# Weight loads of two 128-row blocks each on one queue, and x in four loads instead of sixteen

### Which function is being tuned?

```python
q = (x @ Wq.T).reshape(B, S, 16, 128)
k = (x @ Wk.T).reshape(B, S, 16, 128)
v = (x @ Wv.T).reshape(B, S, 16, 128)
scores = einsum('bshd,bsgd->bshg', q, k) / sqrt(128)
out = einsum('bshg,bsgd->bshd', softmax(scores), v).reshape(B, S, 2048)
x = layernorm(x + out @ Wo.T)
result = x @ base_w.T + base_b
gate = top-2 of softmax(x @ router_w.T + router_b), renormalised   # 8 experts
mid = einsum('nd,edr->ner', x, lora_A) * gate                      # rank 16
x = layernorm(x + result + 2 * einsum('ner,erd->nd', mid, lora_B))
```

### Which lines change?

The three buffers of 256 KB become two pairs of 512 KB: one fixed pair, and 1,024 columns of the idle buffer instead of 512. One transfer on SyncE's queue fills a pair with two successive row blocks; the two steps that use them wait for the same semaphore. GpSimd's queue carries no weights any more. A pair is asked for when both its halves have been used. For Wo the second pair lies where the operands of the first two score groups were, so its first load waits for the second group in place of the first. x comes in four transfers of 1 MB instead of sixteen of 256 KB.

```diff
-        wrawB = [sbuf("wraw0", [128, 512]), sbuf("wraw1", [128, 512])]
+        wrawD = sbuf("wrawD", [128, 1024])
...
-            wbuf_sem = {0: "wa", 1: "wb", 2: "wc"}
-            wbuf_free = {0: ("pe", 0), 1: ("pe", 0), 2: ("pe", 0)}
+            wbuf_sem = {0: "wa", 1: "wb"}
+            wbuf_free = {0: ("pe", 0), 1: ("pe", 0), 2: ("pe", 0), 3: ("pe", 0)}
...
-                        wri = wcount[0] % 3
+                        wri = wcount[0] % 4
                         wcount[0] += 1
-                        wr_ap = wrawB[wri][:] if wri < 2 else w2ap
-                        wsem = wbuf_sem[wri]
-                        fs, fv = wbuf_free[wri]
-                        dw = [(fs, fv)]
-                        if wri == 2 and not s2_used[0]:
-                            dw += list(w2wait)
-                            s2_used[0] = True
-                        dq = "gpsimd" if wri == 1 else "sync"
-                        emit(dq, lambda e, kc=kc, oc0=oc0, wr_ap=wr_ap:
-                             e.dma_start(out=wr_ap,
-                                         in_=wsrc(kc, oc0, 4)),
-                             waits=dw, inc=wsem, by=16)
+                        pair = wrawD if wri < 2 else w2ap
+                        wsem = wbuf_sem[wri // 2]
+                        if wri % 2 == 0:
+                            dw = [wbuf_free[wri], wbuf_free[wri + 1]]
+                            if wri == 2 and not s2_used[0]:
+                                dw += list(w2wait)
+                                s2_used[0] = True
+                            emit("sync", lambda e, kc=kc, oc0=oc0, pair=pair:
+                                 e.dma_start(
+                                     out=pair.rearrange("p (c e) -> p c e", c=2),
+                                     in_=wsrc(kc, oc0, 4, nkc=2)
+                                     .rearrange("(c p) e -> p c e", p=128)),
+                                 waits=dw, inc=wsem, by=16)
                         wready = cnt[wsem]
+                        wr_ap = pair[:, (wri % 2) * 512:(wri % 2) * 512 + 512]
...
-                def f(kc, oc0, noc):
-                    return dram_w[kc * 128:(kc + 1) * 128,
+                def f(kc, oc0, noc, nkc=1):
+                    return dram_w[kc * 128:(kc + nkc) * 128,
                                   oc0 * 128:(oc0 + noc) * 128]
...
-                for kc in range(KC):
+                for kc in range(0, KC, 4):
                     emit("sync", lambda e, kc=kc:
-                         e.dma_start(out=xT[:, kc * T:(kc + 1) * T],
-                                     in_=d_xT[kc * 128:(kc + 1) * 128,
-                                              t0:t0 + T]),
+                         e.dma_start(
+                             out=xT[:, kc * T:(kc + 4) * T]
+                             .rearrange("p (c t) -> p c t", c=4),
+                             in_=d_xT[kc * 128:(kc + 4) * 128, t0:t0 + T]
+                             .rearrange("(c p) t -> p c t", p=128)),
                          waits=([x_free[0]] if kc == 0 else ()), inc="lx", by=16)
...
                 stream_gemm(w_slice(d_wo), avrhs, wo_evac,
                             rhs_wait=[("dv", att_dv)],
-                            w2ap=bufA[:, 0:512],
-                            w2wait=[("pe", score0_pe[0])])
+                            w2ap=bufA[:, 0:1024],
+                            w2wait=[("pe", score1_pe[0])])
```

More of the change, by code:

```diff
@@ L324, in program @@
                 stream_gemm(w_slice(d_wq), xrhs, mk_evac(bufA, bufA_guard),
-                            rhs_wait=xw, w2ap=bufB[:, 0:512],
+                            rhs_wait=xw, w2ap=bufB[:, 0:1024],
                             w2wait=([("pe", cnt["pe"])] if tile else []))
                 stream_gemm(w_slice(d_wk), xrhs, mk_evac(bufB, bufB_guard),
-                            rhs_wait=xw, w2ap=avT[:, 0:512],
+                            rhs_wait=xw, w2ap=avT[:, 0:1024],
                             w2wait=([("st", cnt["st"]), ("su", cnt["su"])]
@@ L333, in program @@
                 stream_gemm(w_slice(d_wv), xrhs, mk_evac(bufC, bufC_guard),
-                            rhs_wait=xw, w2ap=avT[:, 0:512])
+                            rhs_wait=xw, w2ap=avT[:, 0:1024])
                 v_dv = cnt["dv"]
@@ L343, in program @@
                 score0_pe = [0]
+                score1_pe = [0]
                 exp_m = {}; nrm_m = {}; bdt_m = {}; vgt_m = {}
@@ L362, in program @@
                             score0_pe[0] = lastm
+                        if g == min(1, NSG - 1):
+                            score1_pe[0] = lastm
                         exp_m[g] = emit("scalar", lambda e, i=i:
@@ L764, in program @@
                             bias_wait=bias_wait_l, mid_cb=base_mid,
-                            w2ap=bufA[:, 0:512])
+                            w2ap=bufA[:, 0:1024])
                 x2_dv = cnt["dv"]
```

### What did one profiled run look like?

The page is one execution under the profiler, slowest core; times in us unless marked ns, Lnnn a source line. Parts: engine busy times, 40 slices in busy tenths (PEclk is TensorE's granted clock), DMA queues, the critical chain, the costliest instruction groups (busy, mean ns, idle before and its releaser), DMA issues.

```text
span 2462.9 us, 33346 instructions; the slowest of 8 cores (2455.2 to 2462.9 us)
## 1 busy us (share of the span) xinstructions
PE 2193.2 (89%) x9040; PEld 1594.2 (65%) x9040; DVE 1195.7 (49%) x2144; ACT 852.7 (35%) x1568; POOL 127.0 (5%) x235
## 2 busy tenths in 40 slices
PE   5998999899989977899789999989998999779995
PEld 4666666666777653566566666666667667536663
DVE  2544444454554454344445544454446454534444
ACT  2333333333443331233343333333334333313333
POOL 0000000000000000000000000000000000000000
PEclk9999999999999998899989999999999999889997
DMA  4222222222112210222332222222220222012221
GB/s 133 82 86 73 86 83 85 78 78 86 36 53 86 85 53 18 86 77 82 125 129 86 81 77 84 85 79 84 82 84 17 74 82 90 31 52 78 82 82 77
DMA packets 85970, 191.27 MB, mean 78 GB/s; under 512 B 11136, under 2 KB 11552, under 8 KB 84512
## 3 DMA queue, kind: packets, MB, share of 16 engines
q1 hardware_dynamic: 66544, 120.55, 15.4%
q0 software_dynamic: 19248, 68.58, 8.6%
HBM read 180.70 MB, written 8.39 MB: 77 GB/s over the span
## 4 chain that ended last, share of the span: by engine, by line
PE 83%; DVE 6%; issue 5%; ACT 2%; DMA 1%; SPq 0%; DVEq 0%; ACTq 0%; POOL 0%; POOLq 0%
PE pb L234 29%; PE pb L241 23%; PE pb L250 22%; DVE xsp L211 1%; PE pb L710 1%; PE pb L510 1%; PE pb L651 1%; PE pb L357 1%; PE pb L407 1%; PE pb L748 1%; PE pb L391 1%; PE pb L598 1%; DVE wlo L202 1%; ACT pb L539 1%; ACT xsp L208 1%
## 5 line engine op out<-in xcount | busy, mean ns | idle before, releaser
L234 PE MATMUL pb<-xsp,whi 128*128 128x512 f32 x2560 | 758.3, 418 | 153.8 <-DVE xsp L211 86.8
L234 PEld LDWEIGHTS pb<-xsp,whi 128*128 128x128 f32 x2560 | 438.0, 190 | 460.5 <-issue 402.1
L241 PE MATMUL pb<-xsp,whi 128*128 128x512 f32 x2560 | 697.9, 395 | 0.0
L250 PE MATMUL pb<-xsp,wlo 128*128 128x512 f32 x2560 | 690.0, 392 | 0.0
L199 ACT CAST whi<-wraw 128x512 fp32r<-128x512 f32 x427 | 264.8, 620 | 925.3 <-PE pb L250 850.4
L241 PEld LDWEIGHTS pb<-xsp,whi 128*128 128x128 f32 x2560 | 487.1, 190 | 111.5
L250 PEld LDWEIGHTS pb<-xsp,wlo 128*128 128x128 f32 x2560 | 484.0, 189 | 107.1
L202 DVE TENSOR_TENSOR wlo<-wraw,whi 128x512 fp32r<-128x512 f32 x427 | 295.3, 692 | 449.0 <-PE pb L234 337.4
L211 DVE TENSOR_TENSOR xsp<-xTs,xsp 128x512 fp32r<-128x512 f32 x384 | 265.7, 692 | 282.0 <-PE pb L241 268.5
L208 ACT CAST xsp<-xTs 128x512 fp32r<-128x512 f32 x384 | 236.4, 616 | 0.0
L211 DVE TENSOR_TENSOR xsp<-avT,xsp 128x512 fp32r<-128x512 f32 x128 | 88.6, 692 | 92.6 <-PE pb L241 87.7
(11 more groups left out here) (103 smaller groups left out, 1024.4 us busy)
## 6 DMA issues: line engine op xcount, KB each, us to landing
wraw<-wqT SPq DMA_DIRECT2D x43, 256.0 KB, 2.9
bufB<-wqT SPq DMA_DIRECT2D x43, 256.0 KB, 2.9
wraw<-wkT POOLq DMA_DIRECT2D x43, 256.0 KB, 3.1
wraw<-wkT SPq DMA_DIRECT2D x43, 256.0 KB, 2.9
avT<-wvT SPq DMA_DIRECT2D x43, 256.0 KB, 2.9
wraw<-wvT POOLq DMA_DIRECT2D x43, 256.0 KB, 3.1
wraw<-woT SPq DMA_DIRECT2D x43, 256.0 KB, 3.0
bufA<-woT SPq DMA_DIRECT2D x43, 256.0 KB, 2.8
```

Source lines behind the costliest of these rows:

```text
L234: e.matmul(pb[b][0:128, 0:T], whiB[wbi][:].bitcast(F32R)[:, j * 128:(j + 1) * 128], xhiB[wbi].bitcast(F32R), start=st, stop=False),
L241: e.matmul(pb[b][0:128, 0:T], whiB[wbi][:].bitcast(F32R)[:, j * 128:(j + 1) * 128], xloB[wbi].bitcast(F32R), start=False, stop=False),
L250: e.matmul(pb[b][0:128, 0:T], wloB[wbi][:].bitcast(F32R)[:, j * 128:(j + 1) * 128], xhiB[wbi].bitcast(F32R), start=False, stop=sp),
```

### How fast was the old version?

| what | before |
|---|---|
| undisturbed run, us | 2466.5 |
| profiled execution, us | 2464.4 |
| its span on the slowest core, us | 2462.9 |
| spans of the 8 cores, us | 2455.2 to 2462.9 |
| TensorE busy with matmuls | 2193.2 us (89%) |
| VectorE busy | 1195.7 us (49%) |
| ScalarE busy | 852.7 us (35%) |
| TensorE's share of the chain that ended last | 83% |
| moved by SyncE's queue (hardware) | 120.55 MB |
| moved by GpSimd's queue (software) | 68.58 MB |
| weight load of 256 KB, issue to landing | 2.6 to 3.2 us, medians |
| x load of 256 KB, issue to landing | 7.5 us, median of 32 |

### Did it help?

Faster: a run takes 0.85% less time than it did.

| what | before | after |
|---|---|---|
| median of the timed runs, us | 2466.8 | 2447.9 |
| ratio after/before without the slowest executions, 95% interval | | 0.9915 (0.9889 to 0.9942) |
| median span of the cores without a clock dip, us | 2457.6 | 2433.6 |
| profiled execution, span of core 4, us | 2462.9 | 2431.6 |

A forecast was written before the change was run, and what follows sets the result against it. TensorE was taken to set the pace inside a GEMM, with time moving only where loads leave GpSimd's queue: 12 + 7.5 + 1.8 - 1 = 20 us of 2464, so 2444 us, range 2430 to 2464.

The forecast's parts named there:

- The 640 steps stay as they are: Inside a GEMM: TensorE sets 3.03 us per step, loads have 7.5 us, so larger transfers bring nothing there.
- The way to the other side: Inside GEMMs: wide transfers land later than 7.5 us; 0.2 us stall at each of 320 pairs costs 64 us, about 2508 us.
- The two idle times: Last GEMM, weights no longer held in GpSimd's queue: 12 us less in first tile (step 0), 7.5 us in second (step 1).
- The stall of 1.78 us: At 1205.90 us, next tile's x overtakes a GpSimd load; stall goes, 1.8 us less, as SyncE issues weights before x.
- The start: Kernel start: the first weight pair follows 4 MB of x, adding up to 1 us.

### Why was the prediction right?

**The main cause.** The gain comes from weight loads that no longer stand in GpSimd's queue behind a load that waits for TensorE. In the kernel before, the load of the low-rank weights lbF waited for the last matmul ahead of base_w's GEMM, and the weight load behind it went out only then: 10.19 us of idle TensorE in the first tile, 5.90 us in the second. With lbF's load alone moved behind the first weight loads, and nothing else changed, the median span of the cores whose clock did not dip fell from 2457.6 to 2438.3 us: 19.3 of the 24.0 us of the whole change. With only the queue of the weights changed, buffers and sizes as before, it was 2431.6 us, against 2433.6 of the changed kernel.

**The 640 steps stay as they are: right.** It was argued that a step takes 3.03 us by TensorE's own matmuls, that a load has 7.5 us, and that 512 KB would land in 4 to 5. Measured: 3.02 us a step, 7.08 us, and 3.7 to 4.2 us. The way to the other side, a pair that lands late 320 times (64 us more), did not come: inside a GEMM ScalarE's wait before it reads a pair is ended by TensorE and not by the load. The larger transfers changed nothing that can be measured, neither the weights' nor x's (2431.7 us with x in sixteen loads again).

**The two idle times, with the slow step after each: 12 and 7.5 us forecast, right.** On core 4 the last GEMM of the second tile, with its idle time of 5.90 us, became 7.6 us shorter. In the first tile core 4 reached the GEMM's first matmul 10.8 us earlier, counted from the low-rank product just before it, and gained some 2 us more in that step, which began at the higher clock (1.17 us for four matmuls in place of 2.04). That a step after a long idle time is slow was read from the rows: TensorE had been idle 10.19 us and then got the lower of its two clock levels (granted clock 0.50 from 999.1 to 1004.4 us). The Trainium skill, TensorE: Matmul & The Clock Gate, Part 1, says the clock is throttled by default and activity releases it; these traces agree, with 2.04 us for four matmuls after the idle time and 1.17 us without it.

**The stall of 1.78 us where x of the second tile is fetched: right, but not general.** In the kernel before, core 4's x went out on SyncE's queue at 1191.04 us and the last weight load of GpSimd only at 1194.15; ScalarE could read that block at 1203.67. After the change no core has this stall. Before, only three of the 8 cores had one above 0.95 us there (1.20, 1.78 and 1.18 us), so it is worth less than 1 us on the typical core. With lbF's load alone moved, and GpSimd still carrying weights, seven of the 8 cores had it, with 1.3 to 2.1 us.

**The start, up to 1 us slower forecast: wrong in sign.** The first pair follows 4 MB of x on one queue, as argued, yet on core 4 TensorE starts at 24.69 us and not at 25.63; over the 8 cores the mean is 24.5 us in place of 25.6. What brings it is open. SyncE was done issuing x in 2.55 us instead of 10.43, but that is not the reason by itself: with x in sixteen loads again TensorE started at 24.9 us on average, and in the kernel with three buffers, sixteen x loads and every weight load on SyncE's queue at 23.9, earlier than after the change.

**Two terms were missing, together some 4 us on the typical core.** One is the same stall at Wo's GEMM in the first tile, where the weight load stood behind the loads of the router's weights and bias (rwT and rb): 1.0 to 2.2 us on six of the 8 cores before, gone after. The other is at the end. From the issue of the last store to the end of the span it was 8.7 us before (2454.20 to 2462.9 on core 4) and 6.0 us after (2425.58 to 2431.6), and much the same on every core. So 20 us were forecast where 24.0 came. The median of the timed runs fell by less, 18.9 us, since it goes by the slowest core of each execution and the dips (a lower granted clock on some cores for a stretch) are in it. That 2444 us lies within 4 us of the measured 2447.9 is therefore in part luck: the missing terms and the dips, of which the forecast had neither, pull in opposite directions, and where no core had a dip the kernel took 2437.9 to 2439.3 us.

**What stays open.** The cause of the earlier start and that of the shorter end. And on core 4 the stretch from the first matmul of Wo to that of base_w in the second tile became 1.8 us shorter (283.7 to 281.9 us), of which 1.0 us is an earlier return of the higher clock after Wo's start; the other seven cores took 281.3 to 282.0 us already before, so this belongs to that one core in that one execution.

The Trainium skill, DMA: Bandwidth & Descriptors, section "Issuing engines are not separate DMA queues", says that DMAs from all issuing engines run on the same 16 DMA engines and that more issuing engines save only issue time. The runs agree: with no weight issued by GpSimd, and nothing else changed, the kernel lost nothing (median core span 2431.6 us against 2457.6 before), and in the changed kernel the steps still took their 3.02 us. What a second issuing engine did bring here was a second order of waits, and taking lbF's load out of its way alone gave back 19.3 us.

### What carries over to other kernels?

A queue that carries a prefetch must not carry, ahead of it, a load that waits for the end of the stage the prefetch is meant to hide. Look for it at the seams between stages: a weight load issued within a microsecond after a load that waited tens of microseconds, and a consumer whose bracket names the DMA. Put such a load behind the first prefetches or on another queue; larger transfers do not help where loads already land in half the time they have, and with buffers in rotation, check at each stage which buffer comes first and what that one waits for.

### What did the runs show of the hardware?

**The end of this kernel is longer when GpSimd's queue has carried many loads.** The last store is issued by GpSimd in all kernels. Its row, in the kernel before, the one with only lbF moved, the one with all weights on SyncE, and the changed one:

```profile
2454.20 0.53 POOL L582 DMA_DIRECT2D out<-avT  x1 [6.82 <-DVE avT L574]
```

```profile
2432.18 0.53 POOL L582 DMA_DIRECT2D out<-avT  x1 [6.83 <-DVE avT L574]
```

```profile
2427.12 0.53 POOL L582 DMA_DIRECT2D out<-avT  x1 [6.82 <-DVE avT L574]
```

```profile
2425.58 0.53 POOL L589 DMA_DIRECT2D out<-avT  x1 [6.82 <-DVE avT L581]
```

With spans of 2462.9, 2440.7, 2433.4 and 2431.6 us on these cores, 8.7, 8.5, 6.3 and 6.0 us pass from the issue to the end. The first two kernels had a third of their weights on GpSimd's queue, the last two none. With the fixed pair on it, the end took 8.0 us (2473.44 to 2481.4). Over all 8 cores the ranges are 8.5 to 8.7, 8.5 to 8.8, 6.0 to 6.3, 6.0 to 6.3, and 7.7 to 8.0 us with the fixed pair. They go in the order of how many transfers GpSimd issued (235, 235, 22, 22 and 182) and not of how many bytes its queue moved (68.58, 68.58, 12.73, 12.73 and 96.63 MB). The stores themselves land alike, in a median of 4.3 us before and 4.2 after (core 4). Why the number should matter was not tested.

**Pairs of cores lose clock for a stretch.** The view of windows for 230 to 400 us, where core 7 of the changed kernel had its dip and core 4 had none (columns: window and its length, busy us of PE, PEld, DVE, ACT and POOL with the counts, granted clock, DMA share, GB/s):

```profile
230.00:400.00 170.00, 157.89 (x629) 115.01 (x630) 83.68 (x120) 59.32 (x104) 0.00 (x0) 0.99 0.33 81
```

```profile
230.00:400.00 170.00, 163.46 (x587) 124.29 (x588) 75.14 (x108) 54.91 (x96) 0.00 (x0) 0.81 0.29 75
```

The first row is core 4's, the second core 7's. At a granted clock of 0.81 core 7 gets through 587 matmuls in the time of 629; cores 0, 1 and 6 of this execution show 0.81 in the same window, the others 0.98 or 0.99. From Wk's first matmul to Wv's first core 7 takes 220.7 us (231.76 to 452.50) in place of core 4's 207.7 (232.58 to 440.29): 13 us. The Trainium skill's page TensorE: Matmul & The Clock Gate, Part 1, tells of a current limiter that takes the whole die to 13/16 of the clock once three of its cores run dense matmuls and holds it while the load lasts. The size agrees with 0.81. The rest does not agree with this execution: here cores 6 and 7 dipped while 4 and 5 of the same die stayed at 0.99 and 0.98, under the same load, and it was over after some 170 us, with the load going on. A whole die does come to such a level too: in one execution with x in sixteen loads the four cores of one die had mean clocks of 0.795 and 0.796 and took 2629.6 to 2632.6 us. What decides between the two cases is not shown here.
